# A one-element exponential behind each block's first copy, and more products of a zero tile around attention

## The edit

A one-element exponential, written to a tile that nothing reads, is issued on ScalarE right behind the copy of the turned tokens in each of the three blocks. `FILL_END` goes from 9 to 20. In attention's first pair (n = 0), 6 products of the zero tile are issued ahead of the third load of scores, 3 behind it, and 3 behind the projection of the values.

```diff
@@ -76,7 +76,8 @@
-FILL_END = 9
+FILL_END = 20
+FILL_FIRST_PAIR = (6, 3, 3)
@@ -626,6 +627,7 @@
             act.wait_ge(in_turned, CH)
             act.activation(nodes[:, 0, :], mix_bank[:, 0, :], ACT.Copy).then_inc(in_ready, 1)
+            act.activation(sh.touched[:, :], sh.eps[:, 0:1], ACT.Exp)
@@ -1159,8 +1161,12 @@
                     project(w_k, n + 2, k_product)
+                if n == 0:
+                    fill(pe, sh, turn_bank[0], FILL_FIRST_PAIR[0])
                 if this:
                     scores(n, 2)
+                if n == 0:
+                    fill(pe, sh, turn_bank[0], FILL_FIRST_PAIR[1])
                 if last:
                     project_out(n - 2)
@@ -1172,6 +1178,8 @@
                     project_v(n)
+                    if n == 0:
+                        fill(pe, sh, turn_bank[0], FILL_FIRST_PAIR[2])
```

## The program it belongs to

```python
def _L0_ffn_ref(inputs, ew, act_w, We, be, Wq, Wk, Wv, Wo, ln_g, ln_b):
    ...
    for c in range(NUM_NOD):
        ...
        q = ew[c, 0] * (nodes[in_q] @ We[eq] + be[eq])
        k = ew[c, 1] * (nodes[in_k] @ We[ek] + be[ek])
        v = ew[c, 2] * (nodes[in_v] @ We[ev] + be[ev])
        o = _mha(q, k, v, Wq[c], Wk[c], Wv[c], Wo[c])
        nodes[c] = act_w[c] * o + q
    ...
    return _layernorm(out, ln_g, ln_b)

x = x + 0.5 * _L0_ffn_ref(_layernorm(x, axis=-1), ...)
x = x + _L0_attn_ref(_layernorm(x, axis=-1), ...)
x = x + 0.5 * _L0_ffn_ref(_layernorm(x, axis=-1), ...)
```

## Baseline

| what | value |
|---|---|
| time, median of 3 runs | 639.22 us (635.75 to 639.28) |
| profiled execution | 635.98 us |
| its span, slowest core | 634.4 us (cores 627.7 to 634.4) |
| TensorE busy | 572.0 us (90%) |
| ScalarE busy | 453.9 us (72%) |
| VectorE busy | 418.2 us (66%) |
| GpSimd busy | 191.0 us (30%) |
| mean granted TensorE clock, this core | 0.972 of full |

### Its profile

One profiled execution on the slowest core, in us unless ns is written; L12 is line 12 of the kernel. 1 busy time (PEld: TensorE's weight loads), 2 busy tenths in 40 slices (PEclk: granted clock), 3 DMA queues, 4 the chain that ended last, 5 costly groups with the idle time before them and its releaser, 6 DMA issues. The chain is left out here.

```text
span 634.4 us, 22293 instructions; the slowest of 8 cores (627.7 to 634.4 us)
## 1 busy us (share of the span) xinstructions
PE 572.0 (90%) x6603; PEld 369.9 (58%) x6603; DVE 418.2 (66%) x898; ACT 453.9 (72%) x1049; POOL 191.0 (30%) x553
## 2 busy tenths in 40 slices
PE   5699889999999999688999887799899999999994
PEld 3457656666666666324556563356566676666663
DVE  4367657777777775448878843367667777677763
ACT  1277658898888888446567553188878888888884
POOL 5232222342424221046444200232322423242210
PEclk9789989999999999997999999889999999999998
DMA  3545460131413110011112000531311313131100
GB/s 92 72 92 91 130 170 17 46 60 23 76 23 76 27 28 3 2 37 51 48 33 51 18 2 19 62 71 26 70 24 28 73 23 74 28 77 26 24 8 19
DMA packets 57041, 30.44 MB, mean 48 GB/s; under 512 B 43744, under 2 KB 54112, under 8 KB 56800
## 3 DMA queue, kind: packets, MB, share of 16 engines
q1 hardware_dynamic: 55200, 28.62, 20.8%
q10 hardware_dynamic: 1728, 0.39, 0.6%
HBM read 6.18 MB, written 0.26 MB: 10 GB/s over the span
## 5 line engine op out<-in xcount | busy, mean ns | idle before, releaser
L660 DVE TENSOR_REDUCE ffn_neg_max<-ffn_score 128x1 f32<-128x512 f32 x384 | 256.5, 688 | 107.0 <-PE ffn_score L421 105.6
L574 ACT ACTIVATE ffn_probs<-ffn_shifted 128x512 f32<-128x512 f32 x384 | 228.7, 596 | 18.8 <-PE ffn_shifted L441 12.1
L441 PE MATMUL ffn_shifted<-queries,keys 128*128 128x128 bf16 x1536 | 150.4, 220 | 8.1 <-ACT queries L582 4.5
L421 PE MATMUL ffn_score<-keys,queries 96*128 96x512 bf16 x384 | 149.4, 389 | 6.8 <-DMA queries<-ffn_q_parts 6.2
L441 PEld LDWEIGHTS ffn_shifted<-queries,keys 128*128 128x128 bf16 x1536 | 97.5, 98 | 48.7 <-issue 25.3
L793 POOL TENSOR_TENSOR ffn_neg_parts<-ffn_neg_max,zero 128x2 bf16<-128x2 f32 x192 | 37.4, 195 | 279.8 <-DVE ffn_neg_max L660 279.6
L454 PE MATMUL ffn_mix<-ffn_probs,values 128*32 128x128 f32 x3072 | 104.5, 277 | 2.5 <-ACT ffn_mixed L589 1.2
L454 PEld LDWEIGHTS ffn_mix<-ffn_probs,values 128*32 128x32 f32 x3072 | 79.7, 110 | 14.5 <-issue 8.3
L582 ACT ACTIVATE queries<-ffn_neg 4x256 bf16<-4x256 f32 x192 | 72.4, 377 | 6.5 <-PE ffn_neg L429 1.8
L421 PEld LDWEIGHTS ffn_score<-keys,queries 96*128 96x128 bf16 x384 | 37.8, 98 | 29.7 <-issue 26.8
L797 POOL TENSOR_TENSOR ffn_neg_parts<-ffn_neg_max,ffn_neg_parts 128x2 bf16<-128x2 f32 x192 | 37.4, 195 | 28.3 <-POOL ffn_neg_parts L793 1.3
(11 more groups left out here) (149 smaller groups left out, 754.3 us busy)
## 6 DMA issues: line engine op xcount, KB each, us to landing
keys<-ffn_k_parts SPq DMA_DIRECT2D x72, 128.0 KB, 3.7
queries<-ffn_q_parts SPq DMA_DIRECT2D x276, 32.0 KB, 2.0
fold_given<-in_cells SPq DMA_DIRECT2D x6, 513.5 KB, 5.8
aw_weights<-in_attention_weights SPq DMA_DIRECT2D x1, 2048.0 KB, 12.0
a_q_swap<-a_q_raw SPq DMA_DIRECT2D x28, 64.0 KB, 2.0
a_k_swap<-a_k_raw SPq DMA_DIRECT2D x28, 64.0 KB, 2.0
aw_tables<-in_rope SPq DMA_DIRECT2D x1, 512.0 KB, 13.5
queries<-ffn_q_parts ACTq DMA_DIRECT2D x12, 32.0 KB, 5.3
```

Source lines behind the costliest of these rows:

```text
L421: pe.matmul(score_bank[:, item % SCORE_BANKS, :], queries[t % R][0:TERM_ROWS, h, q * P:(q + 1) * P], keys[c % 2][0:TERM_ROWS, h, :], start ...
L441: mm = pe.matmul(shifted_bank[:, k, at * RB:(at + 1) * RB], keys[t // R % 2][:, h, j * P:(j + 1) * P], queries[t % R][:, h, :], start=True ...
L574: act.activation(probs[g % CHAIN][:, h, j:j + count, :].rearrange("p j q -> p (j q)"), shifted_bank[:, k, :], ACT.Exp).then_inc(exp_done, 1)
L660: dve.tensor_reduce(neg_max[n % 4][:, k:k + 1], score_bank[:, item % SCORE_BANKS, :], AX.X, ALU.max, negate=True).then_inc(max_done, 1)
```

## Forecast, written ahead of the run

Where the change acts, a chain of short waits, mostly between TensorE and ScalarE, was taken to bound each block's start. Terms 2.0 + 0.6 + 0.4 = 3.0 us off 639.2 gave 636.2 us, range 632.5 to 639.6.

## Timing with the edit

About level: a run takes 0.47% less time than it did.

With the change the kernel takes 634.0 us (median of 20 runs, 632.06 to 635.53); the kernel before, timed again beside it, takes 636.88 us (20 runs, 633.82 to 640.33). The ratio is 0.9953, 95% interval 0.9935 to 0.9971: 3.0 us less, a small gain, and clear of the noise. Some executions run one to three per cent longer, with a lower granted clock on the cores of one die, and they are left out of every comparison here. The profiled execution took 635.18 us.

What follows compares the result with a forecast made beforehand.

Steps and rivals of the forecast that it cites:

- the three terms: Forecast savings: 2.0 us in the two feed-forward blocks, 0.6 us in attention's first pair, 0.4 us in the passage into attention.
- the table load holds up TensorE in the feed-forward blocks: Start of each feed-forward block: a 1.28 us load precedes the first exponentials, TensorE waits 1.12 us; moving it saves 1.0 us each.
- The price of the moved load: In each feed-forward block, the load moved earlier may cost the next copy 0.1 to 0.2 us, leaving 1.0 us saved.
- The 0.6 us in attention's first pair: Before the third load of scores: the moved load gives 1.2 us, six new products take 1.4 us, about 0.6 us comes through.
- The 0.4 us from nine products at full clock: Passage into attention: nine products that took 3.42 against 2.11 us held up transposes; keeping the clock up saves 0.4 us.
- the eleven more products would delay nothing: End of block one: they take 2.6 us, to 267.3 us, before the next block's products at 267.99, so no delay.
- The way it could have ended slower: Attention's first pair: new products at low clock, 0.4 us each, delay scores and values, shift low-clock stretches onto TensorE work: 641 us.

## Afterwards

### Why the prediction was right, and which step of it missed

The change made the kernel 3.0 us faster (ratio 0.9953), and 3.0 us was the sum forecast; the time itself, 634.0 us, lies in the range of 632.5 to 639.6 us, 2.2 us under the 636.2 us forecast, because the kernel before measured 636.88 us this time and not 639.22. The main cause of the outcome is the table load of 1.28 us that the early exponential takes out of the start of each feed-forward block. TensorE had waited about 1.1 us behind it in each block, on all 8 cores, and that wait is gone; the stages of the traces put its worth at 2.5 us. The products at the end of block one are the second, worth 1.2 us in the mean core span, of which the stages show 0.65 us. Against both stand losses of about 0.7 us in attention (120.37 us in the whole change, 119.65 us with the products at the end of block one alone). One of the three terms came to nothing and the others gave more than forecast; that they made up for each other, so that the sum met the 3.0 us, was luck.

- That the table load holds up TensorE in the feed-forward blocks: shown. In the traces of the kernel before and of two more kernels without the early exponential, TensorE waits 0.86 to 1.22 us there; in the traces of the four kernels with it no core does. With three loads in its place TensorE's wait grew by 3.33 us for 3.33 us of added ScalarE work, and the kernel by 13.7 us. The term was 2.0 us for both blocks. Over the profiled executions with and without the exponentials (four and three kernels, 8 cores each), block three takes 245.40 against 247.13 us and block one 263.07 against 263.81 us: 1.7 and 0.7 us, 2.5 in all. Block one's figure is uncertain by more than half a microsecond, since its cores differ by up to 7 us; cores with the low clock in like places differ by 1.0 us there.
- Why block three gave more than the wait of 1.12 us: the wait was followed by a stretch at the lower clock level (0.51 from 414 to 417 us). The prediction counted the wait and not its echo. Between the first scores and the first mixed heads of block three a core spent 5.9 us at the lower level before and 4.6 us after; at half the clock the 1.3 us less are worth about 0.6 us (an estimate), which with the 1.1 us of the wait gives the 1.7.
- The price of the moved load, 0.1 to 0.2 us on the next copy: from the copy of the tokens to the copy of the keys in block three, cores without the lower clock in that stretch take 2.02 us after and 1.94 before, so 0.1 us was right. The averages, 2.25 and 2.02 us, say nothing of it: two kernels without the exponential have 2.22 and 2.40 us, by the lower clock alone.
- The 0.6 us in attention's first pair did not come: this is the step that missed. The prediction followed ScalarE and TensorE to the third load of scores, which did come 0.7 us earlier in the pair (4.95 us behind its first maxima before, 4.23 us after), and took that for the end of the matter. Behind it stood VectorE and GpSimd. GpSimd's multiplication for the queries came no earlier (5.54 and 5.55 us into the pair), VectorE's query rotation then ran beside it and took 1.51 us in place of 0.77, so that the division started 9.26 us into the pair, and 9.25 us before. With the exponentials alone and no added products the rotation came ahead of GpSimd and the division started at 8.02 us, but it then took 5.20 us in place of 4.17, as a second GpSimd multiplication began inside it. On three cores of the whole change, which kept the upper clock, the division then also took 5.21 us in place of 4.17. With attention's exponential and the first pair's products taken out the ratio was 0.9947, not worse than 0.9953. Attention as a whole took 120.37 us against 120.30.
- The 0.4 us from nine products at full clock: right in size (4.15 to 3.73 us up to the copy of the tokens). That the eleven more products would delay nothing was right too: they ended 0.9 us before the next block's. What was left out is that three of eight cores also lost 1.7 us behind that copy at the lower clock, 0.65 us on average, and none does now. With the products at the end of block one raised from 9 to 20 and nothing else changed, the mean core span fell by 1.2 us.
- The way it could have ended slower was that the first pair's products would delay scores or move the low clock. Alone they did lengthen the mean core span, by 2.0 us, but not by delay: VectorE's third maxima came 6.0 us into the pair with and without them. They kept the clock up, GpSimd's multiplication came early, and VectorE's division took 5.19 us instead of 4.17; that is 1.0 us of the 2.0, and the rest is open. In the whole change their cost was 0.23 us in the first pair (13.70 against 13.47 us on average).

The Trainium skill, page "ScalarE: Activation LUTs", section "What ACT_TABLE_LOAD costs", gives about 1283 ns for the load itself, and all loads here show 1.28 us. By the same section a drain brings every change of table to about 2.66 us; this chip's trace shows 1.50 us from one load to the next with a one-element activation between them (423.33, 424.83 and 426.33 us), and the measurement decides.

### What to carry to other kernels

A table load that stands behind a wait is paid by whoever waits for that engine, here 1.1 us of its 1.28 in each feed-forward block; a one-element call of the next function, placed where the engine idles, moved it for 0.1 us. It paid only where that wait was on the path: the same move in attention was worth nothing. Price a stall of TensorE by the stall and the slow stretch behind it: 3.3 us of added stall cost 5.3 us in one block and 7.6 us in the other. And before counting an earlier result as a gain, follow it to the engine that sets the period: if that is VectorE with GpSimd beside it, an instruction that comes early may only slow its neighbour, as the division in attention's first pair, which grew by 1.0 us for each further GpSimd multiplication that began well inside it.

### What the runs showed of the hardware beyond that

Products of a zero tile raised the granted clock. At the lower level, taken as two times the missing clock times the span, a core spent 29.4 us in the kernel before, 25.8 us with 20 products at the end of block one in place of 9, and 23.0 us in the whole change. But less clock time lost was not always less time. The kernel without the first pair's products had 26.1 us at the lower level and was as fast as the whole change, within the noise. Where a low stretch falls counts as well: with the exponentials alone, four cores lost 1.6 us in attention's seventh pair (13.72 us against 12.08), which no core of the kernel before did. In attention's first pair a low stretch even went with less time. On each of the 19 of 64 traced cores that had none from 8 to 13 us into the pair, TensorE was early, GpSimd's next multiplication fell beside VectorE's division, and the division took 1.0 us longer. In the kernel with the feed-forward exponentials and 20 products at the end of block one, attention took 121.0 us on the two cores of this kind and 119.1 to 119.8 us on the other six.
